# Relation passes that gather each edge tile once into a ring of 85 tiles, with the mix's node tiles streamed from DRAM

## The chip, the cores and the metric

One core of one Trainium2 chip runs the whole program. The metric is the device time of one execution in microseconds (us); lower is better.

## The reference, cut to what matters

The program is a stack of four graph layers over 3125 nodes of 256 features and 53125 edges, sorted by destination (each of the 25000 drawn edges in both directions, and a loop for every node). The first three (attention over eight relations; a convolution with 64 experts; a normalised linear layer) are not changed. The fourth is what the change is about:

```python
ew = edge_attr @ edge_w + edge_b                       # (53125, 256)
for l in range(3):
    residual = x
    msg = relu(x[src] * ew)
    out = 0
    for i in range(3):                                 # three kinds of edge
        h = segment_sum(msg * rel_masks[i][:, None], dst) * inv_cnt[i][:, None]
        out = out + h @ weights[l, i]
    out = out + x @ roots[l] + biases[l]
    x = residual + relu(out)
```

Around it the input of the fourth layer is added to its output, and each row is normalised.

## The kernel before, in words

Edges are cut into 425 tiles of 125 (`EDGE_TILES`, `P`), nodes into 25 tiles of 125 (`NODE_TILES`) and, for the relation passes, into 63 windows of 50 (`WIN`, `WINS`). Since edges are sorted by destination, a tile reaches into one window or a few. A *slot* is a pair of a tile and a window that it touches; there are 490 (`WSLOTS`), so about 65 tiles are worked on again for a second window. Slots are taken in order, ten to a turn of the loop (`RING`), with `by_slots`: the first and the last ten are written out with fixed addresses, the 48 turns between them are one hardware loop.

`relation_pass` is one pass over the slots, once for each of the three layers. For each slot:

- GpSimd gathers the 125 source rows of the slot's tile from the node table in DRAM into `got`, a ring of ten (`gather_rows`, L559), after ScalarE has copied the slot's indices from `win_src` (L569);
- SP fetches the tile's split edge attributes into `attr` (L1795);
- PE multiplies them with the edge weights (two bf16 matmuls, L1822 and L1824), four slots ahead;
- DVE multiplies that with the gathered rows (L1866), ScalarE applies the relu (L1807);
- PE sums the message into the 50 nodes x 3 kinds of the window with a one-hot matrix (`hot`, four matmul passes, L1836);
- DVE adds that to the accumulator `acc`, two slots behind (`add_sum`, L811), and makes the one-hot matrix of the slot ten ahead (L593).

Where in `acc` a slot adds is a number known only at run time. The class `Rows` loads such numbers from a table in on-chip memory into registers: eight at slot 0 of a turn, two at slot 8 (`NEAR` is 8). DVE has one such table in a pass (`places`), and SP one (the tile number); PE has one in the attention stage.

`relation_mix` then turns the accumulator into new node values, a node tile at a time: ScalarE copies the tile of `c.nodes` and the sums (L1907, L1908), PE transposes the node tile (L1918) and does eight matmuls with the three relation weights and the root weight (L1932), DVE scales, adds and applies the relu (L1945 to L1959). The weights are loaded at the start of the mix (L1893 to L1895). The node values live on chip in `c.nodes`; after the last tile the whole table is stored to DRAM in one DMA (L1898), for the gathers of the next pass, and the mix ends when it has landed.

`keep_input` (L2083) copies the input of the fourth layer into `c.nodes_b` ahead of all that, and `add_input` (L2092) adds it at the end. `slot_tables` makes the tables of indices at the start of the program.

Of the kernel before, what the change touches and what calls it, by code (L numbers as in the profile page):

```python
# [18 lines left out]
F32 = mybir.dt.float32  # L19
BF16 = mybir.dt.bfloat16  # L20
I32 = mybir.dt.int32
I16 = mybir.dt.int16
ALU = mybir.AluOpType
# [4 lines left out]
P = 125  # L28
# [12 lines left out]
WSLOTS = -(-(EDGE_TILES + WINS - 1) // RING) * RING  # L41
JC, JP = 5, EDGE_TILES // 5
# [148 lines left out]
def slot_tables(nc, c):  # L191
# [6 lines left out]
    with ExitStack() as ctx:  # L198
# [5 lines left out]
        tmp = sb("clipped", [1, WSLOTS])  # L204
# [19 lines left out]
        with nc.Block() as block:  # L224
# [26 lines left out]
            def _(v):  # L251
# [14 lines left out]
                for turn, (width, tiles, slots, tables) in enumerate(kinds):  # L266
# [21 lines left out]
                    if turn == 1:  # L288
                        do(v.tensor_scalar(c.win_edge_row[0:1, :, 0:RING], by_round[1], float(EDGE_TILES - 1), None, ALU.min))
# [26 lines left out]
                    else:  # L316
# [12 lines left out]
                        do(v.tensor_copy(c.win_src[:, :], taken("src")))  # L329
# [4 lines left out]
            def _(pe):  # L334
                for turn, (width, tiles, slots, tables) in enumerate(kinds):
# [9 lines left out]
                    for n, name in enumerate(tables):  # L345
                        for k in range(JC):
                            mm = pe.matmul(c.ps[n][0:P, 0:slots], flt[name][:, k, :], pick[:, k, 0:slots],
                                           start=(k == 0), stop=(k == JC - 1))
                        mm.then_inc(picked, 1)
# [1409 lines left out]
def relation_pass(nc, c, name, table, acc):  # L1759
# [6 lines left out]
    HALF = KC * REL3 // 2  # L1766
    with ExitStack() as ctx:
# [8 lines left out]
        filled = [c.sem(f"{name}_in{r}") for r in range(RING)]  # L1776
        attr_in = [c.sem(f"{name}_attr_in{r}") for r in range(RING)]
        (copied, let_go, hot_ready, scaled, prod_done, msg_ready, summed, added, clear, act_clear) = (
            c.sem(name + n) for n in ("_rows_copied", "_pool_seen", "_hot_ready", "_edge_scale", "_prod_done",
                                      "_msg_ready", "_summed", "_added", "_clear", "_act_clear"))  # L1780
        with nc.Block() as block:
            @block.gpsimd
            def _(pool):
                gather_rows(pool, rows, got, prod_done, copied, table, filled, let_go, WSLOTS)

            @block.sync
            def _(sp):
                tiles = Rows(sp, name + "_edge_tile", c.win_edge_row, EDGE_TILES - 1)
# [12 lines left out]
            def _(a):  # L1801
                def body(s, i):
                    for r in range(RING):
# [4 lines left out]
                        copy_next_rows(a, s, i, r, c.win_src, rows, filled, copied, WSLOTS)  # L1808
                copy_first_rows(a, c.win_src, rows, filled, copied)
# [35 lines left out]
            def _(v):  # L1845
# [4 lines left out]
                places = Rows(v, name + "_win", c.win_row, WIN * (WINS - 1))  # L1850

# [23 lines left out]
                places.free()  # L1875


def relation_mix(nc, c, name, layer, acc, x_table):

    R = REL3 + 1  # L1880
    with ExitStack() as ctx:
        def sb(n, shape, dt=F32):
            return ctx.enter_context(nc.sbuf_tensor(name + n, shape, dt))
        w, bias = sb("_w", [128, R, KC, D]), sb("_bias", [P, D])
        agg, xs, xt = sb("_agg", [128, 2, KC * REL3, P]), sb("_x", [P, 2, D]), sb("_xt", [128, 2, KC, P])
        out_s = sb("_sum", [P, 2, D])
        load, agg_ready, turned, t_ready, mixed, chain, out, stored = (
            c.sem(name + n) for n in ("_loads", "_agg_ready", "_turned", "_t_ready", "_mixed", "_sum_chain", "_out",
                                      "_stored"))
        with nc.Block() as block:  # L1890
            @block.sync
            def _(sp):
                sp.dma_start(w[:, 0:REL3], c.weights[layer].rearrange("r (c p) o -> p r c o", p=128)).then_inc(load, 16)  # L1893
                sp.dma_start(w[:, REL3], c.roots[layer].rearrange("(c p) o -> p c o", p=128)).then_inc(load, 16)
                sp.dma_start(bias[:, :], c.biases[layer].partition_broadcast(P)).then_inc(load, 16)  # L1895
                if x_table is not None:
                    sp.wait_ge(out, NODE_TILES)
                    sp.dma_start(x_table.rearrange("(t p) d -> p t d", p=P), c.nodes[:, :, :]).then_inc(stored, 16)  # L1898
                    sp.wait_ge(stored, 16)

            @block.scalar
            def _(a):
                def body(t, b, uses):
# [3 lines left out]
                    a.copy(xs[:, b, :], flat(c.nodes[:, tile_at(t), :])).then_inc(agg_ready, 1)  # L1907
# [4 lines left out]
            def _(pe):  # L1912
                def turn(t, b):
                    pe.wait_ge(agg_ready, 2 * t + 1)
                    if known(t, 2):
                        pe.wait_ge(t_ready, t - 1)
                    for k in range(KC):
                        mm = pe.transpose(c.ps[4 + b][:, k * P:(k + 1) * P], xs[:, b, k * 128:(k + 1) * 128],  # L1918
# [3 lines left out]
                def body(t, b, uses):  # L1922
                    turn(t, b)
                    pe.wait_ge(agg_ready, 2 * t + 2)
                    if known(t, 2):
                        pe.wait_ge(out, t - 1)
                    for r in range(R):
                        if r == REL3:
                            pe.wait_ge(t_ready, t + 1)
                        for k in range(KC):  # L1930
                            lhs = agg[:, b, k * REL3 + r, :] if r < REL3 else xt[:, b, k, :]
                            mm = pe.matmul(c.pair[b][0:P, r * D:(r + 1) * D], lhs, w[:, r, k, :], start=(k == 0),  # L1932
# [201 lines left out]
```

## Time and profile before

| | us |
|---|---|
| median of three runs | 7694.96 |
| lowest and highest run | 7693.62, 7697.85 |
| span of the profiled execution, by which its rows are read | 7704.5 |
| the last third: three passes, three mixes, last norm | 5034 to 7704.5 |

The profiled execution is given by its span alone; it is 9.5 us above the median of the runs. Times in rows are counted from the start of the span. Idle time that ends with "issue" is time in which the engine waited for nothing that the profile shows.

### The profile page before, as it was taken

How to read it: one execution, taken by the hardware profiler on the slowest of the kernel's cores; microseconds unless marked ns; L12 is line 12 of the kernel's file. 1: busy time of each engine (PE TensorE's matmuls, PEld its weight loads, DVE VectorE, ACT ScalarE, POOL GpSimd, SP SyncE). 2: the span in 40 equal slices, each digit the busy share in tenths (PEclk: the TensorE clock that was granted, in tenths of full speed). 3: DMA queues.
4: the chain of work that ended last, by engine and by line, in shares of the span. 5: the costliest groups of instructions: out<-in, count | busy, mean ns of one | idle time of the engine just before them, and what ended most of it. 6: DMA issues, size and time to landing. Idle time of an engine off the chain costs nothing. (4 is left out here: it accounts for less than half of the span.)

```text
span 7704.5 us, 126547 instructions
## 1 busy us (share of the span) xinstructions
PE 5263.1 (68%) x22931; PEld 3716.5 (48%) x22932; DVE 4036.5 (52%) x10955; ACT 1465.4 (19%) x4999; POOL 4142.4 (54%) x3388
## 2 busy tenths in 40 slices
PE   6996766477767777199537775057776777767776
PEld 4994443233343334188423333045665666656655
DVE  4334666566654443422144445266665666667666
ACT  0111221111100002022100000223322333223332
POOL 0005786488817783300147872067772778457781
PEclk9996666555575557599755556588888888988888
DMA  1333333333313331288523331344442444234441
GB/s 53 117 117 92 85 85 82 95 84 84 84 31 85 85 85 39 71 267 262 170 63 85 85 85 49 125 116 117 116 115 59 116 117 117 73 99 117 116 117 42
DMA packets 829337, 770.08 MB, mean 100 GB/s; under 512 B 518709, under 2 KB 695314, under 8 KB 828742
## 3 DMA queue, kind: packets, MB, share of 16 engines
q0 software_dynamic: 431360, 435.28, 22.1%
q1 hardware_dynamic: 397910, 334.04, 14.3%
q8 instruction: 26, 0.43, 0.0%
q14 instruction: 41, 0.34, 0.0%
HBM read 659.32 MB, written 105.85 MB: 99 GB/s over the span
## 5 line engine op out<-in xcount | busy, mean ns | idle before, releaser
L559 POOL DMA_INDIRECT rel_got<-x_table,rel_rows x1470 | 1786.2, 1215 | 789.1 <-issue 367.1
L811 DVE TENSOR_TENSOR acc<-acc,banks 128x300 f32 (+2 forms) x2820 | 1248.6, 443 | 1374.2 <-PE banks L1101 757.2
L1836 PE MATMUL banks<-rel_hot,rel_msg 125*128 125x150 f32 x5880 | 1287.1, 350 | 646.4 <-DVE acc L811 464.1
L1836 PEld LDWEIGHTS banks<-rel_hot,rel_msg 125*128 125x128 f32 x5880 | 1004.0, 228 | 857.6 <-issue 350.9
L559 POOL DMA_INDIRECT sum_got<-x_table,sum_rows x900 | 1096.8, 1219 | 524.2 <-ACT sum_rows L569 355.7
L1101 PE MATMUL banks<-sum_got,sum_hot 125*125 125x256 f32 x1800 | 1071.7, 699 | 417.2 <-DMA sum_got<-x_table,sum_rows 244.2
L559 POOL DMA_INDIRECT keys<-key_table,rows_a x450 | 549.0, 1220 | 771.0 <-issue 702.8
L1101 PEld LDWEIGHTS banks<-sum_got,sum_hot 125*125 125x125 f32 x1800 | 444.8, 308 | 1043.4 <-issue 747.8
L1807 ACT ACTIVATE rel_msg<-rel_prod 125x256 f32<-125x256 f32 x1470 | 612.3, 417 | 1552.2 <-DVE rel_prod L1866 1465.1
L1822 PE MATMUL banks<-ew_parts,rel_attr 99*125 99x256 bf16 x1470 | 466.7, 317 | 368.6 <-DMA rel_attr<-attr_parts 368.6
L1866 DVE TENSOR_TENSOR rel_prod<-rel_got,banks 125x256 f32<-125x256 f32 x1470 | 598.0, 407 | 216.2 <-issue 91.3
L559 POOL DMA_INDIRECT got_b<-msg_table,rows_b x450 | 559.2, 1243 | 236.6 <-ACT rows_b L569 139.1
L861 PE MATMUL banks<-msg_b,hot_b 125*125 125x264 f32 x900 | 487.7, 666 | 216.7 <-DVE msg_b L885 195.4
L646 PE MATMUL banks<-nodes_b,hot_t 125*125 x900 | 458.1, 624 | 202.8 <-DVE prod L671 178.2
L593 DVE TENSOR_SCALAR rel_hot<-iota,win_key 125x150 f32<-125x150 f32 x1470 | 527.6, 360 | 0.1
L1824 PE MATMUL banks<-ew_parts,rel_attr 96*125 96x256 bf16 x1470 | 459.1, 312 | 0.0
L861 PEld LDWEIGHTS banks<-msg_b,hot_b 125*125 125x125 f32 x900 | 222.5, 294 | 481.4 <-DVE msg_b L885 227.1
L1822 PEld LDWEIGHTS banks<-ew_parts,rel_attr 99*125 99x125 bf16 x1470 | 235.9, 160 | 379.1 <-issue 369.0
L1509 POOL DMA_INDIRECT chosen<-expert_table,pos x50 | 62.4, 1248 | 600.3 <-ACTq L1504 585.3
L646 PEld LDWEIGHTS banks<-nodes_b,hot_t 125*125 125x125 f32 x900 | 204.6, 283 | 353.9 <-issue 353.8
L569 ACT COPY sum_rows<-src_idx 125x2 int32 (+1 forms) x450 | 85.7, 192 | 1330.9 <-DMA sum_got<-x_table,sum_rows 1263.1
L671 DVE TENSOR_TENSOR prod<-keys,banks 125x256 f32<-125x256 f32 x450 | 189.5, 421 | 247.1 <-DMA keys<-key_table,rows_a 219.5
(323 smaller groups left out, 6719.8 us busy)
## 6 DMA issues: line engine op xcount, KB each, us to landing
w<-in_w SPq DMA_DIRECT2D x226, 512.0 KB
rel_attr<-attr_parts SPq DMA_DIRECT2D x1470, 46.9 KB, 2.5
key_table<-stage SPq DMA_DIRECT2D x25, 1000.0 KB
msg_table<-stage SPq DMA_DIRECT2D x25, 1000.0 KB
rel_got<-x_table,rel_rows POOLq DMA_INDIRECT x1470, 4.1
attr_parts<-attr_split SPq DMA_DIRECT2D x10, 1992.2 KB
sum_got<-x_table,sum_rows POOLq DMA_INDIRECT x900, 4.1
xr<-row_table SPq DMA_DIRECT2D x113, 125.0 KB
```

Source lines behind the costliest of these rows:

```text
L559: pool.indirect_dma_start(ring[:, r, :], None, table, bass.IndirectOffsetOnAxis(rows[:, r:r + 1], 0)).then_inc(filled[r], 16)
L593: v.tensor_scalar(hot[:, (r + ahead) % RING, :], c.iota[0:P, 0:columns], col(c.dloc if key is None else key, s + r + ahead), None, ALU.is_ ...
L646: pe.matmul(c.ps[2 + r % BUFS][0:P, 0:D], hot_t[:, r % 2, :], c.nodes_b[:, ds(t, 1), :].rearrange("p a d -> p (a d)"), start=True, stop=Tr ...
L671: v.tensor_tensor(prod[:, r % BUFS, :], keys[:, r, :], c.ps[2 + r % BUFS][0:P, 0:D], ALU.mult).then_inc(prod_done, 1)
L811: v.tensor_tensor(to, to, part, ALU.add).then_inc(added, 1)
L861: pe.matmul(c.ps[r % BUFS][0:P, 0:W], hot[:, r, :], msg[:, r % BUFS, :], start=True, stop=True).then_inc(summed, 1)
L1101: pe.matmul(c.ps[r % BUFS][0:P, 0:D], hot[:, r, :], got[:, r, :], start=True, stop=True).then_inc(summed, 1)
L1807: a.activation(msg[:, r % BUFS, :], prod[:, r % BUFS, :], ACT.Relu).then_inc(msg_ready, 1)
L1822: pe.matmul(c.ps[n % EW][0:P, 0:D], attr[:, n % RING, 0, :], c.ew_parts[:, 0, :], start=True, stop=False)
L1824: pe.matmul(c.ps[n % EW][0:P, 0:D], attr[0:K, n % RING, 1, :], c.ew_parts[0:K, 1, :], start=False, stop=True).then_inc(scaled, 1)
L1836: mm = pe.matmul(c.ps[6 + r % 2][:, k * COLS:(k + 1) * COLS], msg[:, r % BUFS, k * 128:(k + 1) * 128], hot[:, r, :], start=True, stop=True)
L1866: v.tensor_tensor(prod[:, r % BUFS, :], got[:, r, :], c.ps[r % EW][0:P, 0:D], ALU.mult).then_inc(prod_done, 1)
```

## The change

Each tile is gathered once, into a ring of 85 tiles (`TRING`). GpSimd's loop over the 425 tiles is written out, with indices from `tile_src`, a column for a tile. Before a gather it reports the landing of the gather four tiles back (`tiles_in`), and from tile 85 on it waits until the tile 85 before is surely used (`prod_done`, counted in slots). SP waits for that report before it fetches a slot's attributes. DVE no longer waits for the gather itself; it reads the tile's place in the ring from a second `Rows` table, `held`.

To make room, the node values no longer live on chip through the fourth layer. The mix fetches its node tiles from the table in DRAM into a ring of four, and stores each new tile as it is done. Its weights are loaded at the start of the pass before it. `keep_input` is gone; `add_input` loads the first and the last table and adds them in five parts. `slot_tables` makes the ring places, and one table by transposes.

```diff
+TRING = 85
@@ slot_tables
-                        do(v.tensor_scalar(c.win_edge_row[0:1, :, 0:RING], by_round[1], float(EDGE_TILES - 1), None, ALU.min))
+                        clipped, turns = tmp[0:1, 0:slots], wraps[0:1, 0:slots]
+                        do(v.tensor_scalar(clipped, edge_tile[0:1, 0:slots], float(EDGE_TILES - 1), None, ALU.min))
+                        do(v.tensor_scalar(turns, clipped, float(TRING), None, ALU.is_ge))
+                        for k in range(2, -(-EDGE_TILES // TRING)):
+                            do(v.scalar_tensor_tensor(out=turns, in0=clipped, scalar=float(k * TRING), in1=turns,
+                                                      op0=ALU.is_ge, op1=ALU.add))
+                        do(v.scalar_tensor_tensor(out=turns, in0=turns, scalar=-float(TRING), in1=clipped,
+                                                  op0=ALU.mult, op1=ALU.add))
+                        do(v.tensor_copy(c.win_edge_row[0:1, :, 0:RING], clipped.rearrange("a (i r) -> a i r", r=RING)))
+                        do(v.tensor_copy(c.win_ring_row[0:1, :, 0:RING], turns.rearrange("a (i r) -> a i r", r=RING)))
...
+                            if turn == 1 and name == "src":
+                                mm = pe.transpose(c.ps[n][0:P, k * JP:(k + 1) * JP], flt[name][:, k, :],
+                                                  c.ident[0:JP, 0:JP])
@@ relation_pass
-        got = sb("_got", [P, RING, D])
-        rows = sb("_rows", [P, RING], I32)
+        got = sb("_got", [P, TRING, D])
...
-                gather_rows(pool, rows, got, prod_done, copied, table, filled, let_go, WSLOTS)
+                def report(t):
+                    pool.wait_ge(tile_in[t % INS], 16 * (t // INS + 1))
+                    pool.sem_inc(tiles_in, 1)
+                for t in range(EDGE_TILES):
+                    if t >= SEEN:
+                        report(t - SEEN)
+                    if t >= TRING:
+                        pool.wait_ge(prod_done, t - TRING + WINS)
+                        pool.sem_inc(let_go, 1)
+                    pool.indirect_dma_start(got[:, t % TRING, :], None, table,
+                                            bass.IndirectOffsetOnAxis(c.tile_src[:, t:t + 1], 0))\
+                        .then_inc(tile_in[t % INS], 16)
...
+                sp.dma_start(c.mix_w[:, 0:REL3], c.weights[layer].rearrange("r (c p) o -> p r c o", p=128))\
+                    .then_inc(c.mix_load, 16)
...
+                        sp.wait_ge(tiles_in, j + 1)
+                        sp.sem_inc(tile_seen, 1)
...
-                        copy_next_rows(a, s, i, r, c.win_src, rows, filled, copied, WSLOTS)
-                copy_first_rows(a, c.win_src, rows, filled, copied)
...
+                held = Rows(v, name + "_held", c.win_ring_row, TRING - 1)
...
+                        k = held.at(i, r)
                         v.wait_ge(scaled, s + r + 1)
-                        v.wait_ge(filled[r], 16 * (i + 1))
...
-                        v.tensor_tensor(prod[:, r % BUFS, :], got[:, r, :], c.ps[r % EW][0:P, 0:D],
+                        v.tensor_tensor(prod[:, r % BUFS, :], flat(got[:, ds(k, 1), :]), c.ps[r % EW][0:P, 0:D],
@@ relation_mix
-                sp.dma_start(w[:, 0:REL3], c.weights[layer].rearrange("r (c p) o -> p r c o", p=128)).then_inc(load, 16)
-                sp.dma_start(w[:, REL3], c.roots[layer].rearrange("(c p) o -> p c o", p=128)).then_inc(load, 16)
-                sp.dma_start(bias[:, :], c.biases[layer].partition_broadcast(P)).then_inc(load, 16)
-                if x_table is not None:
-                    sp.wait_ge(out, NODE_TILES)
-                    sp.dma_start(x_table.rearrange("(t p) d -> p t d", p=P), c.nodes[:, :, :]).then_inc(stored, 16)
-                    sp.wait_ge(stored, 16)
+                def fetch(t, b):
+                    if known(t, X):
+                        sp.wait_ge(out, t - X + 1)
+                    sp.dma_start(xs[:, b, :], rows(x_from, t)).then_inc(x_in[b], 16)
+
+                def store(t, b):
+                    sp.wait_ge(out, t + 1)
+                    sp.dma_start(rows(x_to, t), x_new[:, b, :]).then_inc(stored[b], 16)
+
+                def body(t, b, uses):
+                    if known(t, X - 1):
+                        store(t - X + 1, (b + 1) % X)
+                    fetch(t, b)
+                by_ring(sp, body, NODE_TILES, X)
...
-                    a.copy(xs[:, b, :], flat(c.nodes[:, tile_at(t), :])).then_inc(agg_ready, 1)
@@ add_input
+            for g in range(NODE_TILES // G):
+                for to, table in ((c.nodes_b, kept), (c.nodes, last)):
+                    sp.dma_start(to[:, g * G:(g + 1) * G, :], table.rearrange("(t p) d -> p t d", p=P)
+                                 [:, g * G:(g + 1) * G, :]).then_inc(load[g], 16)
...
-            v.tensor_copy(c.nodes_b[:, :, :], c.nodes[:, :, :]).then_inc(done, 1)
...
-            v.tensor_tensor(c.nodes_b[:, :, :], c.nodes_b[:, :, :], c.nodes[:, :, :], ALU.add).then_inc(done, 1)
+            for g in range(NODE_TILES // G):
+                v.wait_ge(load[g], 32)
+                at = slice(g * G, (g + 1) * G)
+                v.tensor_tensor(c.nodes_b[:, at, :], c.nodes_b[:, at, :], c.nodes[:, at, :], ALU.add).then_inc(done, 1)
```

## Rows read from the trace of the kernel before

**Rows 1.** The page: span, and busy time and share of each engine.

```profile
span 7704.5 us, 126547 instructions
PE 5263.1 (68%) x22931; PEld 3716.5 (48%) x22932; DVE 4036.5 (52%) x10955; ACT 1465.4 (19%) x4999; POOL 4142.4 (54%) x3388
```

**Rows 2.** Stages: stretch, length, busy (instructions) PE, PEld, DVE, ACT, POOL, PEclk, DMA, GB/s.

```profile
5035.00:5785.00 750.00, 528.04 (x2940) 450.34 (x2940) 520.93 (x1472) 231.22 (x733) 595.20 (x490) 0.86 0.46 116
5785.00:5888.00 103.00, 93.67 (x450) 80.44 (x450) 65.70 (x150) 28.18 (x50) 0.00 (x0) 0.95 0.03 12
5888.00:5913.00 25.00, 0.00 (x0) 0.00 (x0) 0.00 (x0) 0.00 (x0) 0.00 (x0) 0.55 0.33 118
5787.00:5789.00 2.00, 0.00 (x0) 0.00 (x0) 0.00 (x0) 0.27 (x1) 0.00 (x0) 0.50 1.05 366
```

**Rows 3.** Groups by line, 4600 to 7700: count, busy, mean ns, idle before, its releasers.

```profile
L559 POOL DMA_INDIRECT rel_got<-x_table,rel_rows x1470 | 1786.2, 1215 | 789.1 <-issue 367.1 <-ACT rel_rows L569 361.4 <-DVE rel_prod L1866 60.7
...
L811 DVE TENSOR_TENSOR acc<-acc,banks 128x300 f32 x1470 | 678.9, 462 | 461.0 <-issue 349.6 <-PE banks L1836 106.0 <-DVE acc L811 0.7
...
L1866 DVE TENSOR_TENSOR rel_prod<-rel_got,banks 125x256 f32<-125x256 f32 x1470 | 598.0, 407 | 216.2 <-issue 91.3 <-DMA rel_got<-x_table,rel_rows 70.8 <-PE banks L1824 45.9
```

**Rows 4.** Timeline, start of the first pass: start, duration, engine, idle before, releaser.

```profile
5035.02 1.22 POOL L559 DMA_INDIRECT rel_got<-x_table,rel_rows  x1 [65.17 <-ACT rel_rows L569]
5036.55 1.21 POOL L559 DMA_INDIRECT rel_got<-x_table,rel_rows  x1 [0.31 <-issue]
...
5037.33 7.93 DVE L1847 MEMSET acc<- 128x9450 f32 x1 [2.03 <-issue]
...
5047.60 1.07 DVE L1866 TENSOR_TENSOR rel_prod<-rel_got,banks 125x256 f32<-125x256 f32 x3
```

**Rows 5.** DVE's timeline, first pass: adds of slot 0, slot 8 and slot 0.

```profile
5062.73 0.47 DVE L811 TENSOR_TENSOR acc<-acc,banks 128x300 f32 x1 [1.51 <-issue]
...
5075.14 0.47 DVE L811 TENSOR_TENSOR acc<-acc,banks 128x300 f32 x1 [1.95 <-issue]
...
5303.48 0.47 DVE L811 TENSOR_TENSOR acc<-acc,banks 128x300 f32 x1 [1.98 <-issue]
...
5314.00 0.47 DVE L811 TENSOR_TENSOR acc<-acc,banks 128x300 f32 x1 [0.66 <-issue]
...
5318.62 0.47 DVE L811 TENSOR_TENSOR acc<-acc,banks 128x300 f32 x1 [2.08 <-issue]
```

**Rows 6.** Timeline of the first mix, its first and last tile, and what follows.

```profile
5791.38 0.68 PE L1918 MATMUL banks<-ident,mix_x 125*128 125x125 f32 x2 [7.17 <-DMA mix_bias<-in_biases]
...
5799.52 0.42 DVE L1959 SCALAR_TENSOR_TENSOR nodes<-mix_sum,nodes 125x256 f32<-125x256 f32 x1
...
5887.10 0.42 DVE L1959 SCALAR_TENSOR_TENSOR nodes<-mix_sum,nodes 125x256 f32<-125x256 f32 x1
...
5915.99 0.56 ACT L569 COPY rel_rows<-win_src 125x2 int32<-125x2 int32 x5 [37.02 <-PEq L1890]
```

**Rows 7.** Timeline of the end, DVE.

```profile
7655.43 6.83 DVE L2092 TENSOR_TENSOR nodes_b<-nodes_b,nodes 125x6400 f32<-125x6400 f32 x1 [0.33 <-PEq L1890]
7662.57 0.76 DVE L1017 BATCH_NORM_STATS2 norm_parts<-nodes_b 125x6 f32<-125x256 f32 x2 [0.32 <-PEq L2089]
```

**Rows 8.** The 50 gathers of L1509, written out flat: idle time before them, times.

```profile
  issue: 14.9, 49
```

**Rows 9.** SP's own waits, 5100 to 5700: us in total, times, longest.

```profile
SPq L1795 <- PE banks L1824: 268.5, 223, 4.0
```

**Rows 10.** The page, DMA issues: attribute loads, KB each, us to landing.

```profile
rel_attr<-attr_parts SPq DMA_DIRECT2D x1470, 46.9 KB, 2.5
```

**Rows 11.** Groups by line of `slot_tables` on DVE, 0 to 150.

```profile
L318 DVE COPY dst_s<-banks 125x490 f32<-125x490 f32 x1 | 0.7, 669 | 7.3 <-PE banks L347 7.3
...
L324 DVE SCALAR_TENSOR_TENSOR dst_s<-banks,dst_s 125x490 f32<-125x490 f32 x1 | 0.7, 668 | 13.8 <-PE banks L347 13.8
```

**Rows 12.** PE's timeline in the attention stage, slot 0 of the first turn.

```profile
639.87 0.78 PE L646 MATMUL banks<-nodes_b,hot_t 125*125 x1 [2.13 <-issue]
```

More of the change, by code:

```diff
@@ L328, in _ @@
                         do(v.tensor_scalar(c.win_key[:, :], dst_s[:, :], -1.0, None, ALU.add))
-                        do(v.tensor_copy(c.win_src[:, :], taken("src")))
+                        v.wait_ge(picked, n_picked + tables.index("src") + 1)
+                        do(v.tensor_copy(c.tile_src[:, :], c.ps[tables.index("src")][0:P, 0:EDGE_TILES]))
                     n_picked += len(tables)
@@ L1875, in _, with relation_mix @@
                 places.free()
-def relation_mix(nc, c, name, layer, acc, x_table):
-    R = REL3 + 1
+                held.free()
+def relation_mix(nc, c, name, acc, x_from, x_to):
+    R, X = REL3 + 1, 4
+    w, bias = c.mix_w, c.mix_bias
     with ExitStack() as ctx:
@@ L1883, in sb @@
             return ctx.enter_context(nc.sbuf_tensor(name + n, shape, dt))
[L1884 to L1889, printed above, removed]
+        agg, xs, xt = sb("_agg", [128, 2, KC * REL3, P]), sb("_x", [P, X, D]), sb("_xt", [128, 2, KC, P])
@@ L1890, in relation_mix, with rows @@
+        out_s, x_new = sb("_sum", [P, 2, D]), sb("_x_new", [P, X, D])
+        agg_ready, turned, t_ready, mixed, chain, out = (
+            c.sem(name + n) for n in ("_agg_ready", "_turned", "_t_ready", "_mixed", "_sum_chain", "_out"))
+        x_in = [c.sem(f"{name}_x_in{b}") for b in range(X)]
+        stored = [c.sem(f"{name}_stored{b}") for b in range(X)]
         with nc.Block() as block:
+            def rows(table, t):
+                return table[t * P:(t + 1) * P] if isinstance(t, int) else table[ds(t * P, P)]
@@ new lines, in store @@
+                def store(t, b):
[6 more added lines that the diff above has]
+                by_ring(sp, body, NODE_TILES, X)
+                for t in range(NODE_TILES - X + 1, NODE_TILES):
+                    store(t, t % X)
+                for b in range(X):
+                    sp.wait_ge(stored[b], 16 * len(range(b, NODE_TILES, X)))
@@ L1922, in body @@
                 def body(t, b, uses):
[L1923 to L1924 removed]
+                    turn(t, b, uses)
+                    h = b % 2
+                    pe.wait_ge(agg_ready, t + 1)
                     if known(t, 2):
@@ L2003, in program @@
         c.max_dram = nc.dram_tensor("max_dram", (HEADS, SLOTS, P), F32, kind="Internal").ap()
-        c.x_table = [nc.dram_tensor(f"x_table{k}", (N, D), F32, kind="Internal").ap() for k in range(5)]
+        c.x_table = [nc.dram_tensor(f"x_table{k}", (N, D), F32, kind="Internal").ap() for k in range(6)]
         c.row_table = nc.dram_tensor("row_table", (N * TOPK, D), F32, kind="Internal").ap()
@@ L2074, in clear_semaphores, with add_input, _ @@
     nc.all_engine_barrier()
-def keep_input(nc, c):
-    done = c.sem("input_kept")
+def add_input(nc, c, kept, last):
+    G = 5
+    load = [c.sem(f"ends_loaded{g}") for g in range(NODE_TILES // G)]
+    done = c.sem("input_added")
     with nc.Block() as block:
+        @block.sync
+        def _(sp):
+            for g in range(NODE_TILES // G):
+                for to, table in ((c.nodes_b, kept), (c.nodes, last)):
+                    sp.dma_start(to[:, g * G:(g + 1) * G, :], table.rearrange("(t p) d -> p t d", p=P)
+                                 [:, g * G:(g + 1) * G, :]).then_inc(load[g], 16)
         @block.vector
         def _(v):
-            v.tensor_copy(c.nodes_b[:, :, :], c.nodes[:, :, :]).then_inc(done, 1)
-def add_input(nc, c):
-    done = c.sem("input_added")
-    with nc.Block() as block:
-        @block.vector
-        def _(v):
-            v.tensor_tensor(c.nodes_b[:, :, :], c.nodes_b[:, :, :], c.nodes[:, :, :], ALU.add).then_inc(done, 1)
+            for g in range(NODE_TILES // G):
+                v.wait_ge(load[g], 32)
+                at = slice(g * G, (g + 1) * G)
+                v.tensor_tensor(c.nodes_b[:, at, :], c.nodes_b[:, at, :], c.nodes[:, at, :], ALU.add).then_inc(done, 1)
 _INS = {
```

173 lines of the change are left out of this document (96 added, 77 removed).

## The prediction

> **What bounds the kernel now.** I read the page first. In 7704.5 us PE is busy 68%, GpSimd 54% and DVE 52% [rows 1]; no engine bounds the whole, so the stages have to be read one at a time. The change touches the last third: three relation passes and three mixes, from about 5034 us to the end. The table by stage [rows 2] shows two kinds of stretch. A pass takes 750 us with 490 gathers on GpSimd, and a mix some 103 us in which PE is busy 94 us. The timeline around a mix [rows 6] shows a third kind: between the last DVE instruction of the mix (5887.10 + 0.42) and the next pass (5915.99) nothing computes for 28.5 us, while one store of the node table runs.
>
> In the groups by line [rows 3] GpSimd has 1470 gathers of 1215 ns. Its timeline [rows 4] has them 1.52 us apart, a gap of 0.30 us that no wait makes. 490 x 1.52 = 744 us is the pass, and 15.2 us a turn of ten slots: GpSimd bounds it. But one look at DVE decides this case. DVE is busy only 521 of the 750 us, and still it is not far from bounding. In a turn of the loop (ten slots, 5303.48 to 5318.62, 15.14 us, [rows 5]) it stands still at two places for nothing that the profile names: 0.66 us before the add of slot 8 and 2.08 us before the add of slot 0. These are the places where `Rows.load` fetches two and eight registers. In all it is 349.6 us over 147 turns, 2.38 us a turn [rows 3]. The waits that come from the gathers are small beside it: 91.3 us (no releaser named, where a gather lands late) and 70.8 us (DMA) before the product, together 1.10 us a turn [rows 3].
>
> **The relation pass.** Removed are 65 of 490 gathers a pass (99 us of GpSimd at 1.52), the ACT copies of indices and one wait on DVE. Added on DVE is a second `Rows`, `held`, asked ahead of the product of slots 0 and 8: ten more registers a turn, on the engine that was second. On GpSimd two waits and two increments go with each gather, where it had about three such instructions; code written out flat is no slower there, 50 gathers of the combine stage stand 0.30 us apart too (14.9 us in 49 gaps, [rows 8]). So gathering would take 425 x 1.52 = 646 us, and after the start it is no longer the bound: its ring lets it lead by 22 slots or more, and then it goes at DVE's pace.
>
> What is a turn worth without gathers in the way? From below: the second turn of the first pass ran on a ring that was already full, and took 5075.14 - 5062.73 = 12.41 us, both loads in it [rows 5]. From above: 15.2 less the 1.10 of gather waits is 14.1. The steady turns differ from the early one by waits on PE, 106.0 / 147 = 0.72 us a turn before the add [rows 3] (its granted clock over the pass is 0.86, so for over a quarter of it PE is at 1.2 GHz, [rows 2]), and by small gaps which each lose some of the overlap between DVE instructions. I take 13.5. The new loads have no row. Bounds: nothing, if the sequencer could run them beside other work (the loads present now do not do so, see above); the mean of the present ones, 2.38; the single turn of rows 5, 2.74. I take 2.5, as the same count of registers in the same queue is the nearest row. That gives 16.0 us a turn, with ends at 12.41 + 2.38 = 14.8 and 14.1 + 2.74 = 16.8. Behind the load in DVE's queue stand product 0, then the adds 8 and 9; ACT waits for the product, PE for ACT's message and for the adds. So the stall goes through to all.
>
> The two loads give a price for each register: (2.08 - 0.66) / 6 = 0.24 us [rows 5]. The Trainium skill (Runtime: NRT & Kernel Launch, Instruction fetch mechanics) puts a register load at about 200 ns a register even in bulk, there from HBM. By it ten registers are 2.0 us, the turn 15.5 and the sum below 69 us smaller; the measured row decides.
>
> Per pass: 46 turns x (16.0 - 15.2) = +37; the second turn, which was fast before, +3; the first and last, written out with fixed addresses, +2. So +42, and +126 for three passes. The start stays hidden: attributes can be fetched only when gather 0 is reported, behind the fourth gather (6.1 us, plus 2.5 to land), while DVE clears its half of the accumulators and makes its first masks, until 12.6 us after the first gather [rows 4]. The same covers the weights that now load there. SP gets a wait and an increment a slot; it waited for PE 268.5 of 600 us [rows 9], so that is free.
>
> **The mix.** PE stands 7.17 us before its first transpose, until the mix's own loads land [rows 6]. Now only the first x tile is fetched, some 3.1 us with its issue (an attribute load of 46.9 KB lands in 2.5, [rows 10]), and about 0.9 of the 7.17 is the change of stage: -3.2 each, -10 for three. The end: the 28.5 us of store [rows 6] become the last tile's, some 3.5 us: -25 twice, and +3.5 for the third mix, which stored nothing: -46.5. In between a tile takes 3.65 us and PE sets it (24 tiles in 87.6 us, [rows 6]). Fetch of tile t leaves when tile t-3 is out. With 4.3 us to land behind a store, 3.6 us of PE and 3.1 us of DVE the loop is 11.0 us for three tiles, 3.67 a tile: just covered. I book +3 for three mixes. If the cover is gone by 1 us a tile, it is +75.
>
> **The ends.** `add_input` took 7.1 us (7655.43 to 7662.57, [rows 7]). Now it first loads 6.4 MB. The nearest rows lie far apart. The store of the node table, the same 125-row layout, moves 118 GB/s at a DMA share of 0.33; the mix weights, 128 rows, 366 GB/s at 1.05 [rows 2]. The first gives 54 us, the second 17.5. I take the first, since the layout is that one: 54 + 1.4 (the last fifth of the add) + 2.5 for landing, less 7.1: +51. The Trainium skill (DMA: Bandwidth & Descriptors, Why a DMA increments its semaphore by 16 and not by 1) has the count of engines as the largest number up to 16 that divides the slowest dimension: 5 for 125 rows, 16 for 128. The share of 0.33 agrees with 5 of 16; had every DMA 16 engines, this term would be +14 and the sum 37 us less. `keep_input`'s copy of a node table goes; it can't have been more than the 6.83 us of the add of the same size [rows 7], and with one operand I take half and a little for its block: -4. In `slot_tables` the pick of src over 490 slots becomes transposes. DVE waited 13.8 us for two picked tables [rows 11], so one is 6.9; seven more small operations, 0.67 us each at most, lie in the 7.3 us that DVE waits there for dst [rows 11]. I book -5.
>
> **Sum.** 126 - 10 - 46.5 + 3 + 51 - 4 - 5 = +115 (rounded). Against the profiled span of 7704.5 that is 7819; the median of the runs is 9.5 us lower, 7695, so 7810. The mix and the ends nearly cancel (-11), and so do the +5 a pass beside the turns; the sign is that of the turn, which breaks even at 15.2 us.
>
> **Rivals.** (1) *The other side: the loads cost nothing, because the standstill is not theirs* (a loop branch or a semaphore), or the sequencer runs them beside DVE. Then the turn is 13.5, GpSimd and DVE nearly level at 646 us, and a pass gives back 46 x 1.7 = 78, and the first turns a little more: 7695 - 240 - 11 = 7444. For it: the idle time names no releaser, and 2.03 us of the same kind stand before the memset at the start of a pass, where no register is loaded [rows 4]. Against: it stands in the middle of the loop's body, not at its branch; it goes with the count, two or eight; and PE, which has such a table in the attention stage, has 2.13 us at its slot 0 [rows 12]. It decides from 15.2 us a turn down. 12%. (2) *A near cancel*: the new standstill hides the PE waits, the turn is 14.8 to 15.2, and three passes move by -40 to +15: 7644 to 7699, the middle 7672. For it: the 12.41 turn has no PE wait in it. 15%. (3) *PE's clock*: two standstills within three slots leave PE at 1.2 GHz for most of a turn; the 0.72 us that the adds of a turn wait for PE now [rows 3] would grow. Were it to double on top of a turn at the upper part of my bounds (16.5), the turn is 17.2: 46 x 2.0 + 5 = +97 a pass, 7975. 18%. (4) *The x tiles come late* in the mix, 1 us a tile: 7810 + 75 - 3 = 7882. 5%. The forecast: 50%, its own range 7755 to 7880 (turn 15.6 to 16.5).
>
> **Chances.** A measurement here tells from no change what is over 0.2%, 15 us. Faster: all of (1) and 9 of the 15% of (2), 21%. Same: the other 6%. Slower: the rest, 73%. The range leaves out (1) and the upper half of (3): 7655 to 7940.
>
> **What would show it.** Right: gaps between gathers on GpSimd that DVE's product releases; the product of slot 0 idle for 2 us with no releaser, that of slot 8 for 0.6, and the adds as before; turns of 16.0; a pass of some 792 us; the next pass 3 to 4 us behind a mix; 50 us or more without compute ahead of the last norm. Wrong: gathers still 1.52 us apart to the end of the pass, or turns under 15.2 us with no idle time before product 0; mix tiles over 4 us; or last loads at over 200 GB/s.

## The result, and the profile of the changed kernel

The changed kernel takes 7722.14 us (median of 5 runs, 7715.5 to 7733.53) against 7696.31 (7693.62 to 7702.91) for the kernel before in the same rounds: a ratio of 1.0038, 95% interval 1.0025 to 1.005. It is 26 us slower. The forecast was 7810, so the sign held, the time lies inside the range, and of the 115 us forecast 26 came. The profiled execution has a span of 7718.6 us, 14.1 more than before's.

The page of the changed kernel, span and busy time, to set beside [rows 1]: GpSimd lost 249 us of work, and the time did not fall.

```profile
span 7718.6 us, 126932 instructions
PE 5375.1 (70%) x22926; PEld 3823.6 (50%) x22927; DVE 3990.8 (52%) x10965; ACT 1381.9 (18%) x4189; POOL 3893.4 (50%) x3193
```

Its table by stage (columns as in [rows 2]): the three passes, the three mixes, and the last line the new loads of `add_input`.

```profile
5015.00:5769.00 754.00, 559.48 (x2940) 481.98 (x2940) 505.71 (x1472) 211.75 (x494) 515.54 (x425) 0.79 0.42 106
5769.00:5875.00 106.00, 97.04 (x450) 79.91 (x450) 65.64 (x150) 20.44 (x25) 0.00 (x0) 0.97 0.21 60
5879.00:6636.00 757.00, 572.93 (x2940) 495.93 (x2940) 508.25 (x1472) 211.74 (x494) 515.12 (x425) 0.77 0.42 105
6636.00:6743.00 107.00, 97.23 (x450) 80.06 (x450) 65.65 (x150) 19.99 (x25) 0.00 (x0) 0.97 0.21 59
6745.00:7509.00 764.00, 570.52 (x2940) 495.02 (x2940) 512.33 (x1472) 211.97 (x493) 514.80 (x425) 0.77 0.42 104
...
7619.00:7677.00 58.00, 0.00 (x0) 0.00 (x0) 7.70 (x6) 0.00 (x0) 0.00 (x0) 0.50 0.32 110
```

From its first gather to its last add a pass takes 753, 756 and 763 us where it took 749 to 750. The granted clock fell from 0.86 to 0.79 and 0.77, and PE's busy time rose for the same 2940 matmuls. The same by line, to set beside [rows 3]: before the product DVE now stands for 294.5 us with no releaser, 2.0 us a turn of ten slots. The add's waits for PE seem to have gone from 106.0 to 292.5, but its idle time as a whole has not grown. The line shown counts 50 adds of another stage with the 1470 of the passes; those 1470 alone have 410.0 us, where they had 461.0 before. The standstill ahead of the add of slot 0, 1.49 us on average (1.99 before), is now mostly put down to PE, where it had no releaser before.

```profile
L1809 POOL DMA_INDIRECT rel_got<-x_table,tile_src x1275 | 1545.6, 1212 | 898.3 <-issue 446.7 <-POOLq L1927 220.1 <-DMA rel_got<-x_table,tile_src 123.4
...
L827 DVE TENSOR_TENSOR acc<-acc,banks 128x300 f32 (+1 forms) x1520 | 698.6, 460 | 455.6 <-PE banks L1870 292.5 <-issue 119.9 <-PE banks L1117 38.6
...
L1901 DVE TENSOR_TENSOR rel_prod<-rel_got,banks 125x256 f32<-125x256 f32 x1470 | 590.3, 402 | 331.1 <-issue 294.5 <-PE banks L1858 31.8 <-ACT rel_msg L1843 0.7
```

The gathers no longer hold anything up. In the first pass all 425 stand 1.52 us apart on average, and the last one starts here, 106 us before DVE's last add (5768.21). In the other two passes the last gather is 111 and 117 us ahead of the last add.

```profile
5661.76 1.22 POOL L1809 DMA_INDIRECT rel_got<-x_table,tile_src  x1 [0.34 <-issue]
```

The turns go on after that gather, at 13.9 to 15.9 us, so it is not the gathers that make them long. DVE's timeline, only rows with idle time, over a long turn of the first pass (from the add of slot 0 at 5320.30 to that at 5336.24, 15.94 us), and then over a short one (5245.21 to 5259.18, 13.97 us). Both have the register loads: some 2 us before product 0 (eight held rows), 0.57 before the add of slot 8 (two places), 1.4 to 1.5 before the add of slot 0 (eight places). The long turn has waits for sums and scales of PE besides.

```profile
5320.30 0.47 DVE L827 TENSOR_TENSOR acc<-acc,banks 128x300 f32 x1 [1.54 <-PE banks L1870]
...
5323.82 0.47 DVE L827 TENSOR_TENSOR acc<-acc,banks 128x300 f32 x1 [0.42 <-PE banks L1870]
...
5325.25 0.47 DVE L827 TENSOR_TENSOR acc<-acc,banks 128x300 f32 x1 [0.43 <-PE banks L1870]
...
5326.68 0.47 DVE L827 TENSOR_TENSOR acc<-acc,banks 128x300 f32 x1 [0.42 <-PE banks L1870]
...
5327.74 0.42 DVE L1901 TENSOR_TENSOR rel_prod<-rel_got,banks 125x256 f32<-125x256 f32 x1 [0.37 <-PE banks L1858]
...
5331.80 0.42 DVE L1901 TENSOR_TENSOR rel_prod<-rel_got,banks 125x256 f32<-125x256 f32 x1 [2.06 <-issue]
5332.79 0.47 DVE L827 TENSOR_TENSOR acc<-acc,banks 128x300 f32 x1 [0.57 <-issue]
...
5336.24 0.47 DVE L827 TENSOR_TENSOR acc<-acc,banks 128x300 f32 x1 [1.54 <-PE banks L1870]
```

```profile
5254.72 0.42 DVE L1901 TENSOR_TENSOR rel_prod<-rel_got,banks 125x256 f32<-125x256 f32 x1 [1.79 <-issue]
5255.71 0.47 DVE L827 TENSOR_TENSOR acc<-acc,banks 128x300 f32 x1 [0.57 <-issue]
...
5259.18 0.47 DVE L827 TENSOR_TENSOR acc<-acc,banks 128x300 f32 x1 [1.39 <-issue]
```

The mean turn (turns 2 to 46) is 15.13, 15.22 and 15.32 us in the three passes, against 15.2 before; but before they lay between 14.7 and 15.6, and now they go from 13.9 to 16.3. Five turns of the first pass, in the columns of the table by stage, show with what:

```profile
5064.32:5078.44 14.12, 9.59 (x60) 7.54 (x60) 9.92 (x31) 4.17 (x10) 11.11 (x10) 1.00 0.48 121
...
5245.21:5259.18 13.97, 9.53 (x60) 7.54 (x60) 10.21 (x31) 4.17 (x10) 11.04 (x10) 1.00 0.47 118
...
5320.30:5336.24 15.94, 12.56 (x62) 11.34 (x60) 10.12 (x30) 4.16 (x10) 12.89 (x11) 0.71 0.46 113
...
5412.01:5428.32 16.31, 12.68 (x61) 11.32 (x60) 10.23 (x31) 4.17 (x10) 12.96 (x12) 0.71 0.45 117
...
5503.86:5517.98 14.12, 10.76 (x62) 8.81 (x60) 9.89 (x30) 4.17 (x10) 11.38 (x10) 0.86 0.47 120
```

With TensorE granted its full 2.4 GHz (1.00) a turn is 14.0 to 14.1 us; where much of it runs at 1.2 GHz (0.71 on the mean) it is 15.9 to 16.3. In between the mean alone does not decide: turns at 0.86 and 0.87 take 13.9 to 15.3 us. The short ones among them, as the last line above, have no wait for PE before the adds of slots 2 to 5, the long ones do. In the kernel before, seven turns at 0.98 or more took 14.7 to 15.3 us, like the rest: there the clock made no difference.

### The profile page after: what moved, and what is told of

Its sections match the earlier page's. It is cut to its first block and busy times, and to the rows that moved or that the text cites. A ratio compares the mean times of both kernels' runs of the same rounds, so it can differ in the third digit from the quotient of the medians.

```text
span 7718.6 us, 126932 instructions
## 1 busy us (share of the span) xinstructions
PE 5375.1 (70%) x22926; PEld 3823.6 (50%) x22927; DVE 3990.8 (52%) x10965; ACT 1381.9 (18%) x4189; POOL 3893.4 (50%) x3193
## 5 line engine op out<-in xcount | busy, mean ns | idle before, releaser
L1809 POOL DMA_INDIRECT rel_got<-x_table,tile_src x1275 | 1545.6, 1212 | 898.3 <-issue 446.7
L1870 PE MATMUL banks<-rel_hot,rel_msg 125*128 125x150 f32 x5880 | 1384.0, 371 | 521.6 <-DVE acc L827 472.2
L1870 PEld LDWEIGHTS banks<-rel_hot,rel_msg 125*128 125x128 f32 x5880 | 1090.9, 245 | 724.5 <-DVE acc L827 414.9
L1901 DVE TENSOR_TENSOR rel_prod<-rel_got,banks 125x256 f32<-125x256 f32 x1470 | 590.3, 402 | 331.1 <-issue 294.5
L1856 PE MATMUL banks<-ew_parts,rel_attr 99*125 99x256 bf16 x1470 | 491.8, 335 | 348.1 <-DMA rel_attr<-attr_parts 346.9
L1858 PE MATMUL banks<-ew_parts,rel_attr 96*125 96x256 bf16 x1470 | 482.9, 328 | 0.0
L1856 PEld LDWEIGHTS banks<-ew_parts,rel_attr 99*125 99x125 bf16 x1470 | 252.6, 172 | 365.2 <-issue 333.1
```

What stands on the lines that cost most here:

```text
L1809: pool.indirect_dma_start(got[:, t % TRING, :], None, table, bass.IndirectOffsetOnAxis(c.tile_src[:, t:t + 1], 0))\
L1856: pe.matmul(c.ps[n % EW][0:P, 0:D], attr[:, n % RING, 0, :], c.ew_parts[:, 0, :], start=True, stop=False)
L1858: pe.matmul(c.ps[n % EW][0:P, 0:D], attr[0:K, n % RING, 1, :], c.ew_parts[0:K, 1, :], start=False, stop=True).then_inc(scaled, 1)
L1870: mm = pe.matmul(c.ps[6 + r % 2][:, k * COLS:(k + 1) * COLS], msg[:, r % BUFS, k * 128:(k + 1) * 128], hot[:, r, :], start=True, stop=True)
L1901: v.tensor_tensor(prod[:, r % BUFS, :], flat(got[:, ds(k, 1), :]), c.ps[r % EW][0:P, 0:D], ALU.mult).then_inc(prod_done, 1)
```

## The experiments

All were timed beside the kernel before. "Turn" is ten slots, the mean over turns 2 to 46 of the first pass.

**Without the second table.** Edits to the changed kernel: the held rows go, each product reads a fixed buffer.

```
-                held = Rows(v, name + "_held", c.win_ring_row, TRING - 1)
...
-                        k = held.at(i, r)
...
-  v.tensor_tensor(prod[...], flat(got[:, ds(k, 1), :]), c.ps[...], ALU.mult)
+  v.tensor_tensor(prod[...], still[:, 0, :], c.ps[...], ALU.mult)
```

> The changed kernel without the second register table: DVE multiplies with a still buffer of ones in place of the ring's tile, so the output is not the reference's; gathers, ring and waits stay as they are. Theory (my prediction's turn, with its load term mis-sized): the turn without the loads is the 13.5 us I took, so a pass falls by 46 x 1.7 = 80 us and the kernel to about 7480. Rival (the loads were worth 2.5 us as predicted, and the rest of the turn was smaller than 13.5): the turn is 12.7, the kernel about 7370. Rival (the loads are not what makes the turn; PE at its lower clock does): turn over 14.5, kernel over 7620.

Measured: 7438.88 us (7436.3 to 7443.59), ratio 0.9654 (0.9638 to 0.967). The turn is 13.26. This looks like the forecast's base of 13.5, but it isn't one: PE's timeline has waits for attribute loads, which SyncE sends only once a gathered tile is reported.

```profile
5324.67 0.32 PE L1857 MATMUL banks<-ew_parts,rel_attr 99*125 99x256 bf16 x1 [1.19 <-DMA rel_attr<-attr_parts]
5326.08 0.32 PE L1857 MATMUL banks<-ew_parts,rel_attr 99*125 99x256 bf16 x1 [0.47 <-DMA rel_attr<-attr_parts]
```

That is the pace of gathering: 425 tiles over 49 turns are 8.67 a turn, times 1.52 us is 13.2. DVE's own turn had still to be laid bare.

**The table loaded and not used**, on the changed kernel (with the fixed buffer) and on the kernel before (a second `Rows` beside `places`).

> The changed kernel with the registers of the second table loaded as before, but the product reads a still buffer at a fixed address (output not the reference's). Theory (the load itself costs, not the address from a register): 7720, as the changed kernel, 2.1 us of idle time before the product of slot 0. Rival (part of the cost is the address computed from a register, ten times a turn): the turn is shorter by 0.3 us or more, the kernel by 40 us or more.

> The kernel before with a second register table loaded on DVE ahead of the products of slots 0 and 8, whose values nobody uses. The gathers still set 15.2 us a turn. Theory (loads take 1.7 us net of DVE and the base turn is 13.5): 15.2 us a turn, a level match, so the kernel stays within 30 us of before, 7690 to 7730, and the idle time before products that waits for gathers shrinks. Rival (2.5 us net): turn 16.0, kernel 7800 or more.

Measured: 7439.48 us (ratio 0.9656, 0.964 to 0.9672) and 7703.07 (0.9998, 0.9989 to 1.0008). Neither tells anything, as the loads whose registers nobody reads are not in the compiled program: the first has 124736 instructions, close to the 124595 without the table and not to the 126932 of the changed kernel, and its products stand idle for 4.5 us in all; the second has 126547, as many as the kernel before.

**One register at a time.** `held.load(i, r, r + 1)` ahead of each product in place of eight and two.

> The changed kernel, its second table loaded one register at a time, ahead of each product, in place of eight and two. Theory (a register costs about 0.24 us wherever it is loaded and DVE waits for it): ten standstills of 0.2 to 0.4 us before products, same total, 7700 to 7760. Rival (each load instruction has a fixed cost of its own, which eight registers share): more than 3.5 us of idle time a turn before products, kernel over 7850. Rival (a single load is hidden by the instructions that DVE still has to run, as the pair at slot 8 is hidden in the changed kernel): products idle under 1 us a turn, kernel under 7600.

Measured: 7659.77 us (7655.3 to 7669.37), ratio 0.9945 (0.9928 to 0.9961). The turn is 14.69. At a granted clock of 1.00 it is 14.1, no shorter than in the changed kernel; but the longest of turns 2 to 46 is 15.3 instead of 16.3. In the slowest turns an add waits 0.16 to 0.18 us for a sum where the changed kernel has 0.42, and of 36 turns one has a granted clock of 0.72, the others 0.73 to 1.00. Spread out, the loads cost the same and the clock costs less.

**Without the table and without the wait for tiles.** In addition SyncE's `wait_ge(tiles_in, j + 1)` and its increment go.

> The kernel after, its held table and loads gone, every product reading one fixed buffer of ones, and SyncE no longer waiting for gathered tiles before it loads an edge tile's attributes (the output is not the reference's: products take ones for the gathered rows). This shows the turn of ten steps with neither the second table nor any wait for gathers. The forecast's own base says 13.5 us a turn, so about as long as the first run without the table (13.26) or longer: 7440 to 7480 us. The rival, that the base was too high and that the second table's loads cost more than the 2.5 us booked for them, says 12.2 to 12.5 us a turn, 7290 to 7340 us.

Measured: 7416.57 us (7412.64 to 7419.63), ratio 0.9625 (0.9609 to 0.9641). The turn is 11.80. Two of its turns, at full clock and at 0.86:

```profile
5277.57:5288.95 11.38, 9.50 (x60) 7.54 (x60) 9.97 (x30) 4.17 (x10) 9.09 (x8) 1.00 0.55 130
...
5323.83:5336.38 12.55, 10.37 (x60) 8.96 (x60) 10.44 (x30) 4.16 (x10) 10.11 (x9) 0.86 0.53 124
```

The base is 11.4 to 12.0 at full clock (11.64 on average), not 13.5: the first theory, that the forecast's base is right, falls. The time was forecast wrong by both theories, since it hardly fell below that of the first experiment although the turn is 1.46 us shorter. The timeline at the end of the pass says why. DVE's last add is at 5616.14, the gathers go on 1.52 us apart, and the mix starts 65 us later:

```profile
5675.16 1.21 POOL L1810 DMA_INDIRECT rel_got<-x_table,tile_src  x1 [0.30 <-DMA rel_got<-x_table,tile_src]
5680.29 1.04 SPq L1933 DMA_DIRECT2D mix_x<-x_table  x3
5680.31 1.54 ACT L1955 COPY mix_agg<-acc 128x750 f32<-128x750 f32 x2 [65.24 <-PEq L1798]
```

425 gathers at this pace are the floor of this pass. With them no change of DVE's alone can bring the kernel much under 7417 us.

**An address from a register, without a load.** As the last, but the product's address comes from the loop's register.

> As the run beside it without table and without tile wait, but each product reads its buffer at an address worked out from the loop's register, so that the instruction has a register in its address and no load comes ahead of it (the output is not the reference's). If the cost of the second table is in the loads, the turn is that of the run beside it within 0.1 us. If it is in having a register in the product's address, the turn is longer by 0.1 to 0.3 us a product, 1 to 3 us a turn, 150 to 450 us in all.

Measured: 7419.41 us (7414.9 to 7421.82), ratio 0.9628 (0.9612 to 0.9645). The turn is 12.01, its shortest ones 11.5, nearly as in the run before. The register in the address costs 0.2 us a turn; the loads are the rest.

**The second table on the kernel before, used.**

```
-    v.tensor_tensor(to, to, part, ALU.add)
+    v.tensor_tensor(to, old, part, ALU.add)    # old: acc at the second table's row
...
+                        more.at(i, r)          # ahead of the product of slot r
```

> The kernel before, with a second table of registers on VectorE loaded ahead of the products in groups of 8 and 2 and used (the add reads its sum at the second table's address, which is the same one). If VectorE is paced by the gathers before and has slack in its turn of 15.2 us, part of the 2.5 to 3 us of loads is hidden: 15.2 to 15.8 us a turn, 7700 to 7800 us. If nothing hides them, each turn grows by 2.5 to 2.9 us: 8070 to 8140 us.

Measured: 7710.83 us (7703.2 to 7718.12), ratio 1.0008 (0.9998 to 1.0018). (Part of its adds read their old sum at a row of an earlier turn; the work is the same.) Its lines on DVE:

```profile
L811 DVE TENSOR_TENSOR acc<-acc,banks 128x300 f32 x1470 | 677.2, 461 | 395.1 <-PE banks L1836 290.4 <-issue 100.6
...
L1869 DVE TENSOR_TENSOR rel_prod<-rel_got,banks 125x256 f32<-125x256 f32 x1470 | 587.3, 400 | 319.7 <-issue 275.5 <-PE banks L1824 39.4 <-ACT rel_msg L1807 0.3
```

These are nearly the idle times of the changed kernel (410.0 for the same 1470 adds, and 331.1), with all 490 gathers a pass still there: 2.07 us before product 0, turns of 13.9 to 16.0, a mean of 15.09. The gathers stand 1.52 us apart as before, so the whole second table fits under their pace. What it makes without them is the changed kernel's turn, 15.1 to 15.3, which no gather holds up. The change replaced one bound, 490 gathers at 15.2 us for ten, by another of the same height.

**TensorE kept busy in the standstill.** On the changed kernel, ahead of the waits of slot 0's sum, where PE stands for 2.6 us:

```
+                        if r == 0:
+                            for _ in range(12):
+                                pe.matmul(c.ps[5][0:P, 0:D], c.ew_parts[:, 0, 0:P], c.ew_parts[:, 0, :],
+                                          start=True, stop=True)
```

> The kernel after, with 12 matmuls of 256 bf16 columns into an unused bank once a turn, where TensorE stands idle for some 2.6 us while VectorE loads eight held rows; they feed nothing, the output is the same. In the trace of after a turn of ten steps took 14.0 us where the granted clock was 1.00 and 16.0 us where it was 0.71. If the granted clock is what makes the turn 15.2 instead of 14.0, it stays near 1.00 and the three passes of 49 turns lose up to 1.1 us a turn: 7550 to 7650 us. If the clock only follows a turn that is long for other reasons, or if the fillers delay the sums, 7700 to 7800 us.

Measured: 7647.01 us (7641.2 to 7653.3), ratio 0.9929 (0.9915 to 0.9942): 75 us under the changed kernel by the medians, 1.1% (84 us) by the ratios, for work that nobody needs. The turn is 14.67. Two of its turns:

```profile
5289.63:5303.87 14.24, 10.94 (x72) 8.86 (x72) 10.23 (x30) 4.17 (x10) 11.29 (x10) 1.00 0.50 116
...
5348.07:5364.06 15.99, 12.47 (x72) 11.25 (x72) 10.11 (x31) 4.16 (x10) 12.45 (x11) 0.82 0.48 115
```

The clock does lengthen the turn: over the twelve turns from 5245 on the granted clock lies at 0.82 to 1.00 instead of 0.71 to 1.00, and the adds of slots 2 to 5 wait 0.32 us a turn for sums instead of 0.59. Of turns 2 to 46 none is under 0.75, where the changed kernel has 22. The gain is 0.5 of the 1.1 us; the fillers didn't hold the clock in every turn.

**ScalarE brings the tiles.** It loads the held rows, two and eight at a time, and copies the tile of each slot into one of two buffers, two slots ahead.

```
+                    k = held.values[m]
+                    a.wait_ge(scaled, s + n + 1)
+                    a.copy(cur[:, n % 2, :], flat(got[:, ds(k, 1), :])).then_inc(copied, 1)
...
-                        k = held.at(i, r)
-                        v.wait_ge(scaled, s + r + 1)
+                        v.wait_ge(copied, s + r + 1)
```

> The kernel after, but ScalarE reads the held table (8 registers and 2 at a time, two steps ahead) and copies each slot's tile out of the ring into one of two buffers, from which VectorE's product reads at a fixed address. Same output. If VectorE's loads are what the change costs and ScalarE has the room (its relu takes about a third of the turn), the turn falls to that of the run without a second table, 13.2 to 13.6 us, bound by gathers and attributes: 7440 to 7500 us. If ScalarE becomes the bound (relu 0.45, copy about 0.5 us, loads of 2.5 us and two waits for VectorE a step), 14.5 to 15.5 us: 7620 to 7770 us.

Measured: 7528.13 us (7526.69 to 7531.29), ratio 0.9772 (0.9756 to 0.9788), between the two theories and nearer to the first. The turn is 13.77, and all idle time "for nothing" is gone from the product:

```profile
L827 DVE TENSOR_TENSOR acc<-acc,banks 128x300 f32 x1470 | 678.0, 461 | 459.3 <-issue 348.2 <-PE banks L1886 106.1
...
L1915 DVE TENSOR_TENSOR rel_prod<-rel_cur,banks 125x256 f32<-125x256 f32 x1470 | 590.8, 402 | 81.9 <-ACT rel_cur L1856 81.8
```

What holds it 0.5 us above the pace of the gathers was not taken apart; the wait for ScalarE's copy (81.8 / 147 = 0.56 us a turn) is the candidate. In the first pass it stands before the product of slot 2, the slot before whose copy ScalarE loads its eight registers.

**The fetch ahead of the store** in the mix: SyncE's lines `fetch(t, b)` and `store(t - X + 1, ...)` change places.

> The kernel after, with SyncE's fetch of a mix tile issued ahead of the store of the tile three before. If the 0.23 us that TensorE waits for each x tile is the fetch queued behind the store's wait, a mix tile goes from 3.88 to 3.65 us, 72 tiles, so 17 us less: 7705 us. If the transfer itself is late, no change within 5 us: 7722 us.

Measured: 7718.18 us (7703.71 to 7730.57), ratio 1.0018 (1.0009 to 1.0027), against 1.0038 for the changed kernel. In one timeline the transposes of x tiles stand 3.67 us apart with no wait (5862.34, 5866.01), where the changed kernel has 3.88 and waits like this one:

```profile
5864.64 0.43 PE L1968 MATMUL banks<-ident,mix_x 125*128 125x125 f32 x2 [0.32 <-DMA mix_x<-x_table]
```

By the traces that holds throughout: from the first to the last tile of a mix it is 3.65 us a tile in all three mixes of this run, as in the kernel before, and 3.88 to 3.89 in the changed one. 0.23 x 72 tiles = 17 us, the first theory. The ratios differ by 0.2% (15 us), but their intervals touch, and the median alone (7718) would not show it.

**The final loads split** into 112 and 13 partitions.

> The kernel after, with each load of the last stage split into one of 112 partitions and one of 13. The loads of 125 partitions run at 110 to 117 GB/s with a DMA share of a third and make the last stage 58 us for 6.4 MB. If the number of engines sets this, the split loads run at three times that and the stage takes 18 to 25 us: 7683 to 7690 us. If the tables in DRAM or the queue set it, the stage stays at 58 us: 7722 us.

Measured: 7699.96 us (7692.31 to 7706.76), ratio 0.9998 (0.9989 to 1.0007), 22 us under the changed kernel's median and 0.4% by the ratios. The loads, as a stretch of the table by stage:

```profile
7617.00:7648.00 31.00, 0.00 (x0) 0.00 (x0) 7.09 (x5) 0.00 (x0) 0.00 (x0) 0.51 0.93 209
```

The DMA share goes from 0.32 to 0.93 and the rate from 110 to 209 GB/s. The stage shrinks from 58 to 31 us and not to the 18 to 25 expected: nearly all the engines are busy, but together not three times as fast. So the time lies between the two forecasts.

**The three together.**

> ScalarE bringing the tiles out of the ring, the fetch ahead of the store and the split final loads together, on the kernel after. If the three savings add, 7528 - 17 - 35 = 7476 us; if each of the two small ones is hidden, 7528 us.

Measured: 7474.92 us (7469.86 to 7479.28), ratio 0.9705 (0.9692 to 0.9718). The savings add (7476 forecast). It is 3% faster than both kernels.

## Why the prediction was right and wrong

**The base of the turn, 13.5 us, is the step that failed.** The bounds were 12.41, one early turn, and 14.1, the turn less the waits that the profile ascribed to gathers, and I took a value in the upper half. Measured without gathers in the way it is 11.8 (12.0 with an address from a register), at full clock 11.4 to 12.0: under both bounds. A bound made by taking named waits from a turn that something else paces is no bound: with the gathers gone from the turn, the idle time before the adds shrank too, from 461.0 us [rows 3] to 268.6 without table and tile wait, although its loads of places are the same.

```profile
L827 DVE TENSOR_TENSOR acc<-acc,banks 128x300 f32 x1470 | 673.0, 458 | 268.6 <-PE banks L1869 136.7 <-issue 127.2 <-DVE acc L827 0.2
```

The early turn was no lower bound either. It had 1.95 us before the add of slot 0 [rows 5], where that run has 1.33 on average. Why the same load of eight places makes a shorter standstill there no run shows.

**The loads, 2.5 us, held, but at full clock only.** 14.0 - 11.5 = 2.5 us, shortest turns against shortest; the means of the turns at 0.98 or more, 14.2 (three turns) and 11.8, give 2.4. Before product 0 DVE stands 2.10 us on average, about as long as before the add of slot 0 in the kernel before (1.98, [rows 5]). On the mean a turn with the loads is 15.2 and one without 12.0: 3.2 us. The 0.7 more go with TensorE's clock, which is lower in the kernel with the loads. The two loads did not show as the forecast had them: the product of slot 8 stands without a releaser for 2.6 us in the whole first pass, where 0.6 us a turn was expected.

**The clock costs about 1.2 us a turn, and the forecast had it in the wrong place.** It is the mean turn of 15.2 less the 14.0 at full clock (1.0 against the 14.2). Rival 3 said the adds' waits for PE would double over those before; they did not, in slots 2 to 5 they are 0.59 us a turn, against about as much before (0.57). Before, the gathers' pace covered them; now they count, with 0.2 us before products. That is 0.8 of the 1.2; the rest was not taken apart. Only part of it is shown by an edit: the filler matmuls gave back 0.5 us. The forecast had put all that into its base. So it is 11.5 + 2.5 + 1.2 = 15.2, where the forecast had 13.5 + 2.5 = 16.0: a base of 12.7, clock included, would have been right.

**The near cancel happened for another reason than rival 2 gave.** It lies at 15.1 to 15.3 a turn, but the new standstill did not hide PE's waits, which are as long as before. That two bounds of 15.1 and 15.2 us met is a coincidence of this kernel. It is partly luck too that the sign held: a base 1.5 us too high and loads with their clock 0.7 us too low left the turn just about at the 15.2 where the change breaks even. At such a turn a sign that the forecast had named for being wrong came out as well, gathers still 1.52 us apart to the last: GpSimd never had to go at DVE's pace. The passes gave +22 us instead of +126: 4, 6 and 12. Of that the first two turns, slow now (16.35 and 15.06 in the first pass) and fast before, are 6 us a pass; 5 were booked.

**The other terms**, from the two profiles: starts of the mix 3 us less each, so -9 (-10 booked). Ends of the mix: 3.4 us from the last DVE instruction to the next pass instead of 28.5, and 3.1 more after the third, -47 (-46.5). Mix tiles 3.88 instead of 3.65 us, 72 x 0.23 = +17 (+3 booked: the fetch does queue behind the store's wait, and the loop of three tiles was not just covered; rival 4 in small). `add_input` 58 us instead of 7, +51 (+51). `keep_input` -3 (-4). `slot_tables` -7 (-5). Together +24, and unchanged stages ran 12 us shorter in this profiled execution: +12, with 14.1 measured on the spans. The medians differ by 26, which is about the sum without that drift.

The final loads of 125 rows ran at a DMA share of 0.32, and at 0.93 once 112 of the rows went by themselves; the rate rose 1.9 times. The share is what the Trainium skill has (DMA: Bandwidth & Descriptors, Why a DMA increments its semaphore by 16 and not by 1): 5 engines for 125 rows, 16 for 112. A rate in proportion, 3.2 times, the trace does not show.

The range held the time; the forecast's own range (7755 to 7880) did not.

## What to carry to other kernels

Taking work off the engine that bounds a stage gives back only the distance to the next bound, and if the edit puts a piece on that second engine, both have to be measured without the other: ten gathers and a DVE turn with two tables of registers were 15.2 and 15.1 to 15.3 us. Loads of registers on an engine that is near its bound are paid in full, 2.4 to 2.5 us for ten here; an engine with time left can do them and hand over the data (ScalarE, -194 us against the changed kernel by the medians). When one engine stands still in every turn, look at what the granted clock of TensorE does in that turn, before adding up waits.

## What the runs showed of the hardware

- The same ten-slot turn takes 14.0 us at a granted clock of 1.00 and 16.0 us at 0.71; at 0.86 it takes 13.9 to 15.3. Twelve matmuls of 256 columns that feed nothing, put into TensorE's idle 2.6 us, made the kernel 75 us faster.
- A load of eight registers stands before DVE's product 0 as some 2.1 us of idle time, whether its value is used by that product or by an add; before the add of slot 0 it is 1.3 to 2.0 us, by the kernel. One register at a time costs the same in all.
- DVE's one-hot instruction (125x150) takes 354 ns on average while gathers go on (first pass of the changed kernel, to 5660) and 292 ns after the last one (from 5670).
- Loads of 125 partitions ran at 110 GB/s with a DMA share of 0.32; the same bytes in 112 and 13 partitions at 209 GB/s with 0.93.
